# Attention stage: moving the leaky sums and maximum one step ahead of the routing, and four reorderings around it

### What is the reference?

```python
x: (128, 128, 128) f32; adj: (128, 128)

# attention, of hn = layernorm(x)
Wh  = hn @ W
e   = leaky_relu((Wh @ a1)[:, :, None] + (Wh @ a2)[:, None, :], 0.2)
e   = where(adj > 0 or diagonal, e, -inf)
x   = x + elu(softmax(e) @ Wh)

# experts, of t = layernorm(x), 16384 tokens, 8 experts, best 2 of each token
logits = t @ Wr + br
weights = softmax of the two largest logits (to each other)
y_e = gelu(layernorm_e(t) @ W1[e] + b1[e]) @ W2[e] + b2[e]
x   = x + sum of weight * y_e over the token's two experts
```

### Which lines change?

In each step, VectorE's leaky sums and their maximum are those of group `s+2` instead of `s+1`; they stand behind the first normalization's `nbias` and ahead of the routing, not at the head of the step. ScalarE's exponent of the routing's gap (`egap`) leaves the end of the routing step and comes behind the softmax exponents of the next step. ScalarE's copy of the rows' high halves (`xn_hi`) moves from the end of the step to a place ahead of the normalizations. TensorE computes the ranks ahead of `wh`, not behind it. No operation is added or dropped.

```diff
--- before.py
+++ after.py
@@ -496,6 +496,9 @@
                         last = act.activation(p[:, q, b, :], p[:, q, b, :], ACT.Exp, bias=nmx[:, q, b:b + 1],
                                               accum_out=sm[:, q, b:b + 1])
                     last.then_inc(s_p, 1)
+                if routes(s - 1, (k + 3) % 4):
+                    act.wait_ge(s_gap, (s - 4) // BG + 1)
+                    act.activation(egap[:, :], gap[:, :], ACT.Exp).then_inc(s_egap, 1)
                 g, q = s, k % 2
                 if group(g):
                     act.wait_ge(s_hp, g + 1)
@@ -524,6 +527,13 @@
                     if since(g, 2):
                         act.wait_ge(s_att_ps, g - 1)
                     act.copy(pT[:, q, :, :], ps_pT).then_inc(s_pT, 1)
+                g, q, kg = s - 2, k % 2, (k + 2) % 4
+                if group(g):
+                    act.wait_ge(s_xn, g + 1)
+                    if since(g, 4):
+                        act.wait_ge(s_scat[kg], (g - kg) * 32)
+                    hi = row_out[:, kg, :, 0:D // 2].bitcast(F16)
+                    act.copy(hi[:, :, 0:D - 1], xn[:, q, :, 0:D - 1]).then_inc(s_xn_hi, 1)
                 g, q = s + 3, (k + 3) % 2
                 if group(g):
                     act.wait_ge(s_nbias, g + 1)
@@ -551,16 +561,6 @@
                     if since(g, 2):
                         act.wait_ge(s_s_ps, g - 1)
                     act.copy(hT[:, q, :, :], ps_hT).then_inc(s_hT, 1)
-                if routes(s, k):
-                    act.wait_ge(s_gap, j + 1)
-                    act.activation(egap[:, :], gap[:, :], ACT.Exp).then_inc(s_egap, 1)
-                g, q, kg = s - 2, k % 2, (k + 2) % 4
-                if group(g):
-                    act.wait_ge(s_xn, g + 1)
-                    if since(g, 4):
-                        act.wait_ge(s_scat[kg], (g - kg) * 32)
-                    hi = row_out[:, kg, :, 0:D // 2].bitcast(F16)
-                    act.copy(hi[:, :, 0:D - 1], xn[:, q, :, 0:D - 1]).then_inc(s_xn_hi, 1)
             phase_a(act, slot)
             for e in range(E):
                 v = slice(e * H, (e + 1) * H)
@@ -744,17 +744,9 @@
                     dve.wait_ge(s_veps, s + 4)
                 if group(s - 1):
                     dve.reciprocal(rec2[:, :], v[:, GB:2 * GB]).then_inc(s_rec2, 1)
-                if group(s + 1):
-                    dve.wait_ge(s_relu, s + 2)
-                    if since(s, 1):
-                        dve.wait_ge(s_pT_ps, s)
-                    dve.tensor_tensor(p[:, q1, :, :], ps_s, e_sc[:, q1, :, :], ALU.add).then_inc(s_leaky, 1)
                 if group(s - 1):
                     dve.wait_ge(s_rec2, s)
                     dve.tensor_scalar(v[:, 2 * GB:], rec2[:, :], -EPS, 1.0 + EPS, ALU.mult, ALU.add).then_inc(s_vqe, 1)
-                if group(s + 1):
-                    dve.wait_ge(s_leaky, s + 2)
-                    dve.tensor_reduce(nmx[:, q1, :], p[:, q1, :, :], AXX, ALU.max, negate=True).then_inc(s_nmx, 1)
                 if group(s - 1):
                     dve.wait_ge(s_vqe, s)
                 if roots:
@@ -815,9 +807,17 @@
                     dve.scalar_tensor_tensor(nbias[:, q1, :].rearrange("p (l b) -> p l b", l=2), mv[:, q1, :, :, 0], -1.0,
                                              rinv[:, q1, 0:2 * GB].rearrange("p (l b) -> p l b", l=2),
                                              ALU.mult, ALU.mult).then_inc(s_nbias, 1)
+                if group(s + 2):
+                    dve.wait_ge(s_relu, s + 3)
+                    if since(s, 0):
+                        dve.wait_ge(s_pT_ps, s + 1)
+                    dve.tensor_tensor(p[:, q, :, :], ps_s, e_sc[:, q, :, :], ALU.add).then_inc(s_leaky, 1)
                 if group(s) and not routes(s, k):
                     dve.wait_ge(s_x1, s + 1)
                     stats(s, q, st2, s_stats2)
+                if group(s + 2):
+                    dve.wait_ge(s_leaky, s + 3)
+                    dve.tensor_reduce(nmx[:, q, :], p[:, q, :, :], AXX, ALU.max, negate=True).then_inc(s_nmx, 1)
                 if group(s) and not routes(s, k):
                     mean_variance(s, q, st2, 1, s_stats2, s_aggr2)
                 if routes(s, k):
@@ -1030,14 +1030,6 @@
                     if since(g, 1):
                         pe.wait_ge(s_xT, g)
                     transposes(ps_xT, xn, q).then_inc(s_xT_ps, 1)
-                g, q = s + 3, (k + 3) % 2
-                if group(g):
-                    pe.wait_ge(s_hT, g + 1)
-                    if since(g, 1):
-                        pe.wait_ge(s_wh, g)
-                    for b in range(GB):
-                        last = pe.matmul(ps_wh[:, b, :], hT[:, q, b, :], w_gnn[:, :], start=True, stop=True)
-                    last.then_inc(s_wh_ps, 1)
                 if routes(s, k):
                     pe.wait_ge(s_seen, j + 1)
                     pe.wait_ge(s_both, j + 1)
@@ -1055,6 +1047,14 @@
                     last = pe.matmul(ps_r, ones_b[0:1, :], ecap_b[0:1, :].unsqueeze(1).to_broadcast([1, BLK, E]),
                                      start=False, stop=True)
                     last.then_inc(s_rank_ps, 1)
+                g, q = s + 3, (k + 3) % 2
+                if group(g):
+                    pe.wait_ge(s_hT, g + 1)
+                    if since(g, 1):
+                        pe.wait_ge(s_wh, g)
+                    for b in range(GB):
+                        last = pe.matmul(ps_wh[:, b, :], hT[:, q, b, :], w_gnn[:, :], start=True, stop=True)
+                    last.then_inc(s_wh_ps, 1)
             phase_a(pe, slot)
             pe.wait_ge(s_tab_chain, 1)
             pe.matmul(ps[:, 7, 0:E], ones_b[:, :], seen_b[:, :], start=True, stop=True).then_inc(s_cnt_ps, 1)
```

### Where does the old version spend its time?

How to read it: one execution, slowest core, us unless ns; L and a number is a source line. 1 busy time by engine, 2 the same in 40 slices (tenths; PEclk the granted TensorE clock), 3 DMA queues, 4 the chain that set the end, 5 groups by cost and what they waited for, 6 DMA issues and landing times.

```text
span 889.1 us, 23337 instructions
## 1 busy us (share of the span) xinstructions
PE 669.3 (75%) x6594; PEld 572.5 (64%) x6595; DVE 668.7 (75%) x2419; ACT 553.0 (62%) x1043; POOL 556.0 (63%) x552
## 2 busy tenths in 40 slices
PE   3787777777777776575699999999999999992000
PEld 2566555666566655421598999999999999991000
DVE  4688988888988898956377777777777777772890
ACT  2687777777777777433476777777777777770000
POOL 1016677777677777777077777777777777776000
PEclk9887988887988799555799999999999999996555
DMA  6743111111111111113345444444444444441999
GB/s 189 209 137 109 50 50 50 50 50 50 43 54 53 50 48 55 49 53 107 53 87 96 94 93 99 96 92 96 101 97 98 100 93 96 94 87 42 421 408 283
DMA packets 172245, 92.93 MB, mean 105 GB/s; under 512 B 121208, under 2 KB 160781, under 8 KB 170144
## 3 DMA queue, kind: packets, MB, share of 16 engines
q1 hardware_dynamic: 138656, 49.81, 23.2%
q0 software_dynamic: 16896, 34.12, 12.2%
q10 hardware_dynamic: 16640, 8.39, 3.2%
HBM read 30.74 MB, written 44.73 MB: 85 GB/s over the span
## 4 chain that ended last, share of the span: by engine, by line
issue 26%; POOL 24%; DVE 15%; ACT 14%; PE 12%; DMA 4%; POOLq 1%; SPq 0%; ACTq 0%; DVEq 0%
POOL y_d L481 21%; ACT arena L534 5%; ACT arena L545 5%; PE ps L1039 4%; POOL rows_d L471 3%; PE ps L973 3%; PE ps L994 2%; DMA w2h<-y_d 2%; DVE x L810 1%; DVE st L645 1%; ACT arena L496 1%; PE ps L996 1%; DVE x L947 1%; DVE arena L751 1%; DVE x L949 1%
## 5 line engine op out<-in xcount | busy, mean ns | idle before, releaser
L481 POOL DMA_INDIRECT y_d<-w_stage,y_idx x272 | 290.5, 1068 | 106.0 <-issue 106.0
L471 POOL DMA_INDIRECT rows_d<-row_out,idx x256 | 259.6, 1014 | 113.4 <-issue 90.5
L581 ACT ACTIVATE arena<-ps 128x1024 f32<-128x1024 f32 x136 | 138.8, 1021 | 102.9 <-PE ps L1093 100.6
L1106 PE MATMUL ps<-w2h,arena 128*128 x2176 | 198.2, 220 | 3.7 <-DVE arena L921 3.7
L1106 PE MATMUL ps<-w2l,arena 128*128 x1088 | 192.3, 220 | 0.0
L1106 PEld LDWEIGHTS ps<-w2h,arena 128*128 128x128 f16 x2176 | 165.1, 98 | 11.7 <-issue 4.4
L921 DVE TENSOR_TENSOR arena<-arena 128x1024 f16<-128x1024 f32 x136 | 161.1, 1222 | 13.0 <-ACT arena L585 12.9
L1091 PE MATMUL ps<-w_stage,w1h 128*128 128x256 f16 x544 | 149.5, 275 | 18.9 <-DMA w_stage<-rows_d 17.6
L1092 PE MATMUL ps<-w_stage,w1h 128*128 128x256 f16 x544 | 149.4, 275 | 0.0
L1093 PE MATMUL ps<-w_stage,w1l 128*128 128x256 f16 x544 | 149.3, 274 | 0.0
L585 ACT CAST arena<-arena 128x1024 f16<-128x1024 f32 x136 | 142.2, 1046 | 7.9
(11 more groups left out here) (170 smaller groups left out, 1191.4 us busy)
## 6 DMA issues: line engine op xcount, KB each, us to landing
x<-in_x_dram SPq DMA_DIRECT2D x16, 512.0 KB, 3.8
out_dram<-x ACTq DMA_DIRECT2D x16, 512.0 KB, 6.2
y_d<-w_stage,y_idx POOLq DMA_INDIRECT x272
w_stage<-in_L_ffn_W_dram SPq DMA_DIRECT2D x16, 256.0 KB, 5.8
rows_d<-row_out,idx POOLq DMA_INDIRECT x256, 2.3
w1h<-y_d SPq DMA_DIRECT2D x4, 1024.0 KB, 7.5
w1l<-y_d SPq DMA_DIRECT2D x4, 1024.0 KB, 7.6
w2h<-y_d SPq DMA_DIRECT2D x4, 1024.0 KB, 7.9
```

What stands on the lines that cost most here:

```text
L471: pool.indirect_dma_start(rows_d[:, :], bass.IndirectOffsetOnAxis(ap=idx[:, kg, n:n + 1], axis=0), row_out[:, kg, n % GB, :], None).then_i ...
L481: pool.indirect_dma_start(y_d[:, :], bass.IndirectOffsetOnAxis(ap=y_idx[:, k, c:c + 1], axis=0), yw[:, k % YB, c, :], None, bounds_check=P ...
L581: act.activation(hid(q)[:, v, :], ps_up[:, v, :], ACT.Gelu, scale=1.0 / WS).then_inc(s_gelu, 1)
L1106: last = pe.matmul(ps_y(q)[:, n, :], part(q)[:, c, n * 128:(n + 1) * 128], w[:, v], start=c == 0 and m == 0, stop=c == HC - 1 and m == 2)
```

### How fast was the old version?

| | before |
|---|---|
| time, median of 3 runs (range) | 890.37 us (888.57 to 890.87) |
| time of the profiled execution | 890.82 us |
| its span in the profile | 889.1 us |
| busy: TensorE, VectorE, ScalarE, GpSimd | 669.3, 668.7, 553.0, 556.0 us |
| GpSimd's 256 scatters (L471) | busy 259.6 us, mean 1014 ns |
| GpSimd idle before the scatters, in all | 113.4 us, of it 90.5 us "issue" |
| VectorE busy, 200 to 250 us | 43.19 of 50 us |
| TensorE busy and granted clock, 200 to 250 us | 36.23 of 50 us, 0.86 |
| ScalarE waiting for the maximum (L496 for L757), 100 to 380 us | 44.7 us, 12 times |
| TensorE waiting for the leaky sums (L992 for L751), 100 to 380 us | 23.0 us, 11 times |

### What did the forecast say?

GpSimd's stream of 256 scatters was taken to bound the attention stage; 9 us of vanished waits and about 1 us from an earlier first scatter gave 890.4 - 10 = 880.4 us, predicted as 880.5 us, range 873 to 889 us.

### Did it help?

| | before | after |
|---|---|---|
| median, with the runs made beside it | 889.47 us (886.77 to 890.87) | 879.54 us (879.08 to 882.91) |
| span of the profiled execution | 889.1 us | 878.1 us |
| first scatter starts | 71.83 us | 70.95 us |
| last scatter has landed | 423.29 us | 412.87 us |
| GpSimd's 256 scatters: busy; idle "issue" | 259.6; 90.5 us | 256.5; 84.1 us |

The account below looks back on a forecast made before the run.

Parts of the forecast that it names:

- the stream of scatters sets the end of the stage: Attention stage: GpSimd's 256 scatters, 0.96 us each and 0.30 us apart, need at least about 323 us and take about 349.
- the expert stage shifts as a whole: After the last scatter: the expert stage moves earlier as one block, so 890.4 - 10 = 880.4 us.
- 9 of some 13 us of waits between scatters vanish: GpSimd's longer waits, at the head of a pair of groups: 9 us of the 13 were to go.
- the first scatter comes about 1 us sooner: Start of GpSimd's scatter stream: an earlier first scatter was to save about 1 us.
- longer scatters are left as they are: GpSimd's stream: the rest of the excess over 323 us is scatters that run longer, which the change leaves.
- the sum of 10 us: Whole kernel: 9 us of vanished scatter waits and about 1 us from an earlier first scatter, taken off 890.4 us.
- the picks start about 0.6 us later: Routing step: a cost of the change, the picks starting about 0.6 us later.
- the step as a whole still gets shorter: Attention steps: net saving of 0.5 to 1.4 us per pair of steps; the slow pair of about 23.2 comes near 22.
- the exponent, now behind the softmax exponents, delays the routing: Routing step: a cost, routing waits for an exponent behind four softmax exponents; no separate size, counted in the net.
- sums and ranks add up to the gain: Attention steps: TensorE no longer waits for the sums, nor the ranks for `wh`; both in the net 0.5 to 1.4 us.
- The forecast way to a slower end: Sums, maximum, late exponent delay row addresses; GpSimd waits 0.4 us more in each of 15 pairs: 896 us; slower 0.08.

### Why was the prediction right, and where some of its terms were wrong?

The main cause of the gain is that new rows come sooner, for a pair of groups every 21.4 us where it was 22.2, so that GpSimd is less often without rows to scatter. GpSimd scatters in one stream, 0.96 us and a gap of 0.30 us each, and the expert stage starts when the last of 256 scatters has landed. Its idle time between them fell from 90.5 to 84.1 us. The scatters' own time fell by 3.1 us, and the first began 0.9 us sooner; together this is 10.4 of the 11.0 us by which the span became shorter. Moving the leaky sums and their maximum alone brought as much: that kernel took 880.6 us, the whole change 879.5, the kernel before 889.5 to 890.7 in three sets of runs.

- That the stream of scatters sets the end of the stage, and that the expert stage shifts as a whole: right. From the last landing to the end, the kernel takes 465.8 us before, 465.2 after, and 464.0 to 465.7 in six other orders.
- That 9 of some 13 us of waits between scatters vanish: 6.4 did. This is the term that was mis-sized. Only 9.8 of the 13 us stood at the head of a group, where GpSimd waits for rows, and of these 5.2 went; the rest stood ahead of two other scatters, one of which waits 1.9 us in every trace. Some pairs still come late (a wait of 1.52 us at 220.30).
- That the first scatter comes about 1 us sooner: 0.9 us.
- That longer scatters are left as they are: wrong. They took 256.5 us where it was 259.6. The 3.1 us make up for the term above, so the sum of 10 us was met by two errors of opposite sign: that the time came within 1 us of the forecast is in part luck.
- That the picks start about 0.6 us later: over the first 13 routing steps, VectorE came from `nbias` to the logits in 1.17 us on average before and in 2.03 us after, 0.86 us more. That the step as a whole still gets shorter: right. VectorE no longer has sums and maximum at the head of the step, and a pair of steps became 0.8 us shorter on average, within the 0.5 to 1.4 us that were forecast. After, pairs took 20.6 to 22.6 us.
- That the exponent, now behind the softmax exponents, delays the routing: it does, by 2.1 us in five steps in all, and with it alone put back the kernel took 878.3 us. With the sums moved and the ranks not, though, it cost 5.0 us (885.6 against 880.6 us).
- That sums and ranks add up to the gain: the prediction counted both in one net figure. The ranks and the high halves moved without the sums took 883.3 us. The two ways are alternatives: with either one, and with both, the rows of a pair come every 21.4 us. GpSimd would need 20.8 us (16 scatters of 1.00 us with 0.30 us between), so the pace is still that of the rows; what holds it at 21.4 isn't shown.
- The copy of the high halves had no term in the sum. It should have had one: moved together with the sums and nothing else, it made the kernel take 894.1 us, 13.4 more than with the sums alone. It puts 0.52 us on ScalarE ahead of the normalizations to which the ranks are tied. In the whole change the ranks ahead of `wh` make up for it: with only the ranks put back behind `wh` the kernel took 894.4 us.

The forecast way to a slower end was rows that come later because sums, maximum and late exponent stand ahead of the row addresses. These three alone didn't lead there: with them the kernel took 885.6 us, less than before. Rows did come later, every 22.6 and 22.8 us, in two of six other orders, through another operation: the copy of the high halves, with the ranks left behind `wh`. The whole change escapes it by the order of the ranks, which the prediction mentioned and didn't price.

### What carries over to other kernels?

Where a serial stream of transfers sets the end of a stage, count its pieces times their pace; what is above that is the most that a faster producer can bring, and two ways to it need not add. Look for the engine that runs dry at the head of a batch, and price every moved operation by what stands behind it in its own engine's queue: half a microsecond of copying ahead of the chain to the batch's end cost more than the move it accompanied gained. Of waits that are to vanish, take out those where the stream doesn't wait for the producer, and ask which of its pieces will run longer or shorter beside the moved work.

### What did the runs show of the hardware?

Scatters grow longer beside some of VectorE's operations. Timelines of the kernel before, the same moment on both engines:

```profile
207.31 1.42 POOL L471 DMA_INDIRECT rows_d<-row_out,idx  x1 [0.30 <-issue]
```

```profile
207.23 0.68 DVE L784 TENSOR_TENSOR row_out<-arena,row_out 128x508 f16<-128x508 f32 x1
```

I took each scatter up to 372 us with what VectorE did during its first 0.96 us. Before, 43 of the 72 that met one of L784, L790 and L810 (the rows' low halves and two sums of the attention output, about 0.68 us each, both inputs in SBUF) took over 1.0 us, and 4 of the 146 others did. Of 25 that met L765 in their first half microsecond, as large but with one input in PSUM, only the very first scatter did. After, the figures are 40 of 87, and 2 of 139; what these scatters took beyond 0.96 us fell from 12.8 to 9.2 us. This is where the 3.1 us come from.

What counts is which of the two starts first. Before, 44 scatters started when such an operation was already under way and had more than 0.13 us left; each took 0.96 us plus what was left of the operation less 0.13 us, within 0.02 us. Above, the operation ends at 207.91, 0.60 us after the scatter's start, which gives 1.43 us against 1.42. None of the 26 that met one only after their own start took longer. After, it is 42 scatters, and none of 41; the 2 and 4 that are left began at the same moment or found less than 0.13 us of the operation left. What was left of the operation was 0.42 us on average before and 0.34 us after, so a meeting cost less. The prediction didn't count on this shift.

The Trainium skill, "SBUF — State Buffer", section "Who interferes with whom", says that a VectorE instruction with two SBUF inputs contends with a GpSimd instruction that reads SBUF; the trace agrees, 1.42 against 0.96 us. The same section infers that a `tensor_tensor` leaves the making of descriptors alone; the scatters here did lengthen beside one, and the measurement decides. Which part of a scatter waits isn't shown.

TensorE's granted clock fell behind a pause of about 2 us. In the kernel that moves the sums, the maximum and the high halves alone, TensorE paused 2.01 us ahead of the transposes of a step that doesn't route, after work at a granted clock of 0.95 (230.7 to 237.7 us):

```profile
237.75 0.76 PE L973 MATMUL ps<-ident,arena 128*128 128x128 f32 x4 [2.01 <-ACT arena L541]
239.29 1.12 PE L973 MATMUL ps<-ident,arena 128*128 128x128 f32 x4 [0.78 <-ACT arena L552]
240.20 1.92 PE L1039 MATMUL ps<-w_gnn,arena 128*128 128x128 f32 x8
```

From 237.7 to 246 us the granted clock was 0.59, so mostly the lower level of 1.2 GHz, and `wh` took 1.92 us, against 1.14 us ten microseconds later, where the granted clock was 1.00 (2.4 GHz). From 70 to 340 us the pause stood in every pair, between 1.9 and 2.1 us; with the sums alone it was 1.1 to 2.0 us. In 25 steps between 70 and 360 us `wh` took 1.5 us or more 21 times here, 12 times with the sums alone and 9 times before. The slow stretch lies right ahead of the sums that VectorE waits for, and the order with more of it waited 20.8 us for them, the sums alone 5.4 us. That fits, but the whole change has a pause of 2.00 us and `wh` at 1.92 us in some steps too and waits 6.9 us in all. Nor does the mean clock order the kernels: from 70 to 360 us it was 0.85 before, 0.81 with the sums alone, which is faster, and 0.80 here. How much of the 13.4 us is the clock's stays open.
